# Projection and matched context as three float32r products, in a pipeline turned by one stage

**Trace summary.** How to read it: one execution, slowest core, us unless ns; L and a number is a source line. 1 busy time by engine, 2 the same in 40 slices (tenths; PEclk the granted TensorE clock), 3 DMA queues, 4 the chain that set the end, 5 groups by cost and what they waited for, 6 DMA issues and landing times.

```text
span 259.4 us, 5162 instructions
## 1 busy us (share of the span) xinstructions
PE 229.9 (89%) x1373; PEld 197.5 (76%) x1373; DVE 163.8 (63%) x506; ACT 127.0 (49%) x309; POOL 119.1 (46%) x172
## 2 busy tenths in 40 slices
PE   7688999999993599359989999999999999999981
PEld 7577788898882387148878888888888888887871
DVE  1558877687644353429997756565666656574875
ACT  2256777775520360035532656566565656564320
POOL 1968987545877277710240133434343433434400
PEclk9999999999997599858999999999999999999999
DMA  6999900000222124322400243343434332019855
GB/s 178 273 406 406 384 10 3 0 0 3 82 104 103 44 82 144 124 102 68 125 18 21 61 128 101 106 113 94 115 86 122 92 104 83 24 45 299 253 214 226
DMA packets 18115, 32.05 MB, mean 124 GB/s; under 512 B 3030, under 2 KB 9307, under 8 KB 18088
## 3 DMA queue, kind: packets, MB, share of 16 engines
q1 hardware_dynamic: 14160, 22.42, 27.2%
q0 software_dynamic: 3408, 8.46, 8.7%
q10 hardware_dynamic: 520, 0.84, 0.9%
HBM read 19.95 MB, written 12.67 MB: 126 GB/s over the span
## 4 chain that ended last, share of the span: by engine, by line
PE 66%; DVE 13%; issue 9%; ACT 5%; another core or an unknown queue 3%; DMA 2%; POOL 1%; DVEq 0%; ACTq 0%; POOLq 0%
PE bank L931 42%; PE bank L1049 3%; PE bank L1136 3%; PE bank L1056 3%; PE bank L987 3%; PE bank L1156 3%; DVE ew_lo L237 2%; DVE acc L635 2%; DMA acc<-in_x 2%; DVE act_lo L603 2%; ACT s_in L466 2%; DVE st L641 2%; PE bank L1008 1%; PE bank L1006 1%
## 5 line engine op out<-in xcount | busy, mean ns | idle before, releaser
L418 POOL DMA_INDIRECT parts<-y_out,dst x39 | 39.1, 1002 | 70.8 <-DVE dst L858 67.2
L864 DVE TENSOR_TENSOR act<-act,bank 128x256 f32<-128x256 f32 x39 | 16.4, 421 | 34.3 <-issue 25.0
L390 POOL DMA_INDIRECT rows<-hrows,slot x32 | 32.0, 1000 | 10.9 <-issue 10.0
L554 ACT ACTIVATE act<-bank 128x256 f32<-128x256 f32 x39 | 15.0, 385 | 37.0 <-PE bank L931 37.0
L931 PE MATMUL bank<-ew_hi,m_xt_hi 128*128 x78 | 30.9, 396 | 0.0
L931 PE MATMUL bank<-ew_hi,m_xt_lo 128*128 x78 | 30.8, 395 | 0.0
L931 PE MATMUL bank<-ew_lo,m_xt_hi 128*128 x78 | 30.7, 394 | 0.0
L655 DVE TENSOR_TENSOR act<-act,bank 128x512 f32<-128x512 f32 x16 | 10.9, 684 | 25.6 <-remote 14.5
L430 ACT ACTIVATE act_hi<-act 128x512 fp32r<-128x512 f32 x16 | 10.1, 632 | 31.3 <-DVE act L655 18.2
L931 PE MATMUL bank<-ew_hi,act_hi 128*128 x78 | 25.2, 323 | 0.2 <-DVE act_lo L603 0.2
L931 PE MATMUL bank<-ew_hi,act_lo 128*128 x78 | 21.9, 281 | 0.0
(11 more groups left out here) (164 smaller groups left out, 630.1 us busy)
## 6 DMA issues: line engine op xcount, KB each, us to landing
ew_raw<-in_chunks SPq DMA_DIRECT2D x12, 512.0 KB, 10.8
hrows<-rows SPq DMA_DIRECT2D x39, 130.0 KB, 2.1
acc<-in_x SPq DMA_DIRECT2D x8, 256.0 KB, 4.7
low_buf<-parts SPq DMA_DIRECT2D x4, 512.0 KB
high_buf<-parts SPq DMA_DIRECT2D x4, 512.0 KB, 5.5
sw_raw<-in_chunks SPq DMA_DIRECT2D x3, 512.0 KB, 7.7
out<-acc SPq DMA_DIRECT2D x3, 512.0 KB, 2.6
rows<-pad_rows SPq DMA_DIRECT2D x9, 130.0 KB
```

The lines of the kernel that those rows point to most:

```text
L390: pool.indirect_dma_start(out=rows, out_offset=bass.IndirectOffsetOnAxis(ap=slot[:, h, k, i:i + 1], axis=0), in_=hrows[:, HT * h + i, :], ...
L418: pool.indirect_dma_start(out=parts, out_offset=bass.IndirectOffsetOnAxis(ap=dst[:, t:t + 1], axis=0), in_=y_out[:, t % SLOTS, :], in_offs ...
L554: a.activation(act[:, p, 0:I], M_H[p][:, 0:I], ACT.Silu).then_inc(s["m_sil"], 1)
L864: TT(act[:, p, 0:I], act[:, p, 0:I], M_H[p][:, I:2 * I], ALU.mult).then_inc(s["m_prod"], 1)
```

**Timings so far.**

| | before |
|---|---|
| device time, median of 3 | 259.99 us (259.25 to 261.15) |
| profiled execution, time / span | 261.08 us / 259.4 us |
| PE busy | 229.9 us (89%), 1373 matmuls |
| DVE busy | 163.8 us (63%) |
| ACT busy | 127.0 us (49%) |
| POOL busy | 119.1 us (46%) |
| mean granted TensorE clock | 0.959 of full speed |

**Reference program.**

```python
# x: 2 x 1024 x 256, ctx: 2 x 77 x 256, W: 256 x 256, 8 experts, top 2
def matched(x, y, y_mask, W, b):
    x_proj, y_proj = relu(x @ W.T + b), relu(y @ W.T + b)
    scores = where(y_mask[:, None, :], -inf, x_proj @ y_proj^T)
    return softmax(scores) @ y

def ffn(h):
    shared = (silu(h @ gate_w) * (h @ up_w)) @ down_w           # inner width 512
    top_logits, top_idx = top_k(h @ w_router, 2)
    w = softmax(top_logits)
    moe = sum over k of w[k] * ((silu(h @ fc1[e][:, :256]) * (h @ fc1[e][:, 256:])) @ fc2[e]),  e = top_idx[k]
    return moe + shared

x = x + tanh(g_xattn) * matched(layernorm(x), ctx, mask, W, b)
x = x + tanh(g_ffn)   * ffn(layernorm(x))
```

**Change tried.** Projection and matched context become three products each: `mm3` on W, the turned rows, the exponentials and the context, each cut into high (ScalarE) and low (VectorE). In the stage loop TensorE turns the rows of a stage one stage ahead, and multiplies the matched context one stage later. The first group's rows are normalized by VectorE in place of GpSimd. The first choice of the router's first half stands inside the last stage, and its weights are computed on VectorE. The shared units are issued as gate and up apart, between the last turns and routers. The rank of the second half is spread between the gate matmuls of unit 5. Five weight chunks that VectorE cut in both parts get their high part from ScalarE and their low part from GpSimd, between the scatters. The allocation of the new tiles, the names of semaphores, the first group's normalization, the weighing and the places where only a name or a wait follows are left out here; `matched`'s and `project`'s low parts are `turn_e` and `turn_x` of VectorE, a subtraction each.

```diff
...
@@ -394,22 +385,38 @@
 
             done = 0
             for t in range(NG):
-                if t in (1, 2, 3):
-                    rstd_first(2 * t, 2 * t + 2)
-                if 2 <= t + 1 < NG:
-                    norm_first(t + 1)
+                if t == 0:
+                    rstd_first(2, 4)
+                if t + 2 < NG:
+                    norm_first(t + 2)
+                if t == 1:
+                    rstd_first(4, 6)
                 if 0 <= t - 2:
                     rstd_second(t - 2)
-                for i in range(done, done + chunks_at(t)):
+                if t in (3, 4):
+                    rstd_first(t + 3, t + 4)
+                for i in range(done, done + chunks_at(t - 1)):
                     cut_lo(pool, i)
-                done += chunks_at(t)
+                done += chunks_at(t - 1)
+            for i in range(done, IN_A):
+                cut_lo(pool, i)
+            weight_fields(0)
+            scatter(0, 0, 1)
             rstd_second(NG - 2)
-            weigh_first()
-            weight_fields(0)
+            scatter(0, 1, 3)
             rstd_second(NG - 1)
-            scatter(0)
+            scatter(0, 3, 8)
+            cut_lo(pool, MID[0])
+            scatter(0, 8, 12)
+            cut_lo(pool, MID[1])
+            scatter(0, 12, 2 * HT)
+            cut_lo(pool, MID[2])
             weight_fields(1)
-            scatter(1)
+            scatter(1, 0, 6)
+            cut_lo(pool, MID[3])
+            scatter(1, 6, 11)
+            cut_lo(pool, MID[4])
+            scatter(1, 11, 2 * HT)
             for i in LAST:
                 cut_lo(pool, i)
             for t in range(N_TILES):
...
@@ -519,28 +537,29 @@
             norm_second(NG - 3)
             turn_h(NG - 3)
             softmax_exp(NG - 1)
+            copy_eT(NG - 1)
+            weight_tanh(0)
             silu(0)
-            copy_eT(NG - 1)
 
             norm_second(NG - 2)
-            turn_h(NG - 2)
-            weight_tanh(0)
             silu(1)
             silu_hi(0)
+            turn_h(NG - 2)
+            silu_hi(1)
 
             norm_second(NG - 1)
             silu(2)
-            silu_hi(1)
             turn_h(NG - 1)
             silu_hi(2)
-            i = BY_DVE.stop
+            i = IN_A
             for n in range(3, U0 - 1):
                 if n == 5:
                     weight_tanh(1)
                 silu(n)
-                for i in range(i, min(i + 2, CHUNKS)):
-                    cut_hi(i)
-                i = min(i + 1, CHUNKS)
+                more = 3 if n < 8 else 2
+                for j in range(i, i + more):
+                    cut_hi(j)
+                i += more
                 silu_hi(n)
 
             def m_x(t, p):
...
@@ -730,58 +769,63 @@
                 v.tensor_copy(slot[:, h], slotf[:]).then_inc(s["slots"], 1)
 
             def cut_later(u):
-                mine = range(BY_DVE.stop, LAST.start)
+                mine = [i for i in range(IN_A, CHUNKS) if i not in MID + LAST]
                 first = sum(m for w, m in LATER.items() if w < u)
                 for i in mine[first:first + LATER.get(u, 0)]:
                     cut_lo(v, i)
-                    after(v, "chunk_lv", len(BY_DVE) + mine.index(i) + 1)
-
-            def cut_both(i):
-                v.wait_ge(chunk_in[i // 2], 16)
-                raw_, hi_, _ = chunk_bufs(i)
-                v.tensor_copy(hi_, raw_).then_inc(s["chunk_hv"], 1)
-                after(v, "chunk_hv", BY_DVE.index(i) + 1)
-                cut_lo(v, i)
-
-            for t in range(NG):
+                    after(v, "chunk_lv", mine.index(i) + 1)
+
+            after(v, "y_h", 1)
+            lo(y_lo[:], y_raw[:], y_hi[:], "y_l")
+            after(v, "mask_b", 1)
+            turn_x(1)
+            for t in range(1, NG):
+                softmax_in(t - 1)
+                if 2 <= t:
+                    residual(t - 2)
                 if 0 <= t - 2:
-                    residual(t - 2)
                     stats_second(t - 2)
-                if 0 <= t - 1:
-                    if t == 1:
-                        after(v, "mask_b", 1)
-                    softmax_in(t - 1)
-                if t in (0, 1, 2):
-                    stats_first(2 * t + 2)
-                    stats_first(2 * t + 3)
-                if 0 <= t - 3:
-                    cut_both(BY_DVE[t - 3])
-                if 0 <= t - 1:
-                    softmax_out(t - 1)
+                if t == 1:
+                    stats_first(4)
+                if t == NG - 1:
+                    after(v, "const_c", 7)
+                    read_logits(0)
+                softmax_out(t - 1)
+                if t == 1:
+                    stats_first(5)
+                if t == 4:
+                    stats_first(7)
+                if t <= 2:
+                    turn_x(t + 1)
+                if t == NG - 1:
+                    first_choice(0)
+                turn_e(t - 1)
+                if t == 3:
+                    stats_first(6)
+                if 3 <= t < NG - 1:
+                    turn_x(t + 1)
                 if 0 <= t - 3:
                     turn_h(t - 3)
 
-            after(v, "const_c", 7)
-            read_logits(0)
+            softmax_in(NG - 1)
+            second_choice(0)
+            weigh(0)
+            turn_e(NG - 1)
+            turn_h(NG - 3)
+            slots(0, bank[7])
             residual(NG - 2)
             stats_second(NG - 2)
-            softmax_in(NG - 1)
-            turn_h(NG - 3)
-            first_choice(0)
-            second_choice(0)
             softmax_out(NG - 1)
+            product(0)
 
             residual(NG - 1)
             stats_second(NG - 1)
-            slots(0, bank[7])
+            product_lo(0)
+            product(1)
             turn_h(NG - 2)
-            product(0)
-            product_lo(0)
-
-            product(1)
             product_lo(1)
+            product(2)
             turn_h(NG - 1)
-            product(2)
             product_lo(2)
 
             read_logits(1)
...
@@ -933,20 +977,18 @@
                         i += 1
                 return ins
 
-            after(pe, "const_i", 2)
-            for _ in range(14):
-                pe.matmul(bank[2][:, 0:P], ident[:], ident[:], start=True, stop=True)
-            pe.wait_ge(wt_in, 16)
-            pe.wait_ge(yT_in, 16)
-            for o in range(K):
-                for k in range(K):
-                    ins = pe.matmul(bank[7][:, o * B * J:(o + 1) * B * J], wt[:, k, o * P:o * P + P], yT[:, k, :],
-                                    start=k == 0, stop=k == K - 1)
-            ins.then_inc(s["yp_ps"], 1)
+            def project_context():
+                pe.wait_ge(wt_in, 16)
+                pe.wait_ge(yT_in, 16)
+                for o in range(K):
+                    for k in range(K):
+                        ins = pe.matmul(bank[7][:, o * B * J:(o + 1) * B * J], wt[:, k, o * P:o * P + P], yT[:, k, :],
+                                        start=k == 0, stop=k == K - 1)
+                ins.then_inc(s["yp_ps"], 1)
 
             def turn_x(g):
                 after(pe, "xn_ready", GT * (g + 1))
-                after(pe, "xt", g)
+                after(pe, "xt_l", g)
                 for k in range(K):
                     for j in range(GT):
                         ins = pe.transpose(bank[0][:, k * GN + j * P:k * GN + j * P + P],
@@ -954,13 +996,12 @@
                 ins.then_inc(s["xt_ps"], 1)
 
             def project(g):
-                after(pe, "xt", g + 1)
+                after(pe, "wt_l", 1)
+                after(pe, "xt_l", g + 1)
                 after(pe, "xp", K * g)
                 for o in range(K):
-                    for k in range(K):
-                        ins = pe.matmul(BP[o][:, 0:GN], wt[:, k, o * P:o * P + P], xt[g % 2][:, k, :],
-                                        start=k == 0, stop=k == K - 1)
-                    ins.then_inc(s["xp_ps"], 1)
+                    mm3(BP[o][:, 0:GN], lambda k: both(wt_hi, wt_lo, full_, k, slice(o * P, o * P + P)),
+                        lambda k: both(xt_hi[g % 2], xt_lo[g % 2], full_, k, full_), K).then_inc(s["xp_ps"], 1)
 
             def scores(g):
                 after(pe, "xp", K * (g + 1))
@@ -974,18 +1015,20 @@
 
             def turn_e(g):
                 after(pe, "sc_exp", GT * (g + 1))
-                after(pe, "eT", g)
+                after(pe, "eT_l", g)
                 for j in range(GT):
                     ins = pe.transpose(bank[3][0:J, j * P:(j + 1) * P], s_in[g % 2][:, j, :], ident[:])
                 ins.then_inc(s["eT_ps"], 1)
 
             def matched(g):
-                after(pe, "eT", g + 1)
+                after(pe, "y_l", 1)
+                after(pe, "eT_l", g + 1)
                 after(pe, "resid", GT * g)
                 b = batch_of(g)
                 for j in range(GT):
-                    ins = pe.matmul(bank[4][:, j * D:j * D + D], eT[g % 2][:, j * P:j * P + P], y_sb_[:, b, :],
```

(198 more changed lines are left out.)

43 lines of the change are left out of this document (13 added, 30 removed).

**Outcome.** The edit saved 5.7% of the run time.

| | before | after |
|---|---|---|
| device time, median | 259.71 us (4 runs) | 245.75 us (4 runs, 244.42 to 246.38) |
| ratio | | 0.9426 (95% interval 0.9388 to 0.9465) |
| profiled execution, time / span | 261.08 / 259.4 us | 244.42 / 242.7 us |
| PE busy | 229.9 us (89%) | 222.6 us (92%) |
| DVE busy | 163.8 us (63%) | 174.8 us (72%) |

A forecast was written before the change was run, and what follows sets the result against it. The prediction took TensorE to bound the kernel where the change acts most. From 260.0 us it subtracted 7.5 (three products), 1.5 (turned pipeline) and 2.5 (spread rank), giving 248.5 us, range 242 to 256 us.

The forecast's parts named there:

- 9.0 us for the first part: Stage pipeline, projection and matched context: 7.5 us saved by three products, 1.5 us by turning the pipeline one stage.
- 2.5 us for the holes: Second half's rank, 79.0 to 88.1 us: spreading it among gate matmuls may partly cover issue waits, gaining only 2.5 us.
- the scatters would go on holding the engines up: Later holes in the time of the scatters: all 32 scatters are kept, so only 2.5 us gain was counted.
- the strongest counter-case: Scatters stretched by five GpSimd subtractions: two more 7.96 us holes outweigh 11.5 us gained, about 264.4 us; slower given 0.05.
- spreading the rank would partly cover the first hole: Second half's rank, 79.0 to 88.1 us: issue waits perhaps partly covered when spread among gate matmuls; 2.5 us gained.
- three products save TensorE 0.9 us a stage: Eight-stage pipeline: projection falls from 15.9 to 11.5 us, matched context from 8.9 to 5.8, together 7.5 us.
- another 1.5 us on the turned pipeline: First stages: turning the pipeline by one stage should recover 1.5 us of exposed waits for other engines.

**Why the time was right and its reasons were not.**

The forecast was 248.5 us (242 to 256) and the time is 245.75 us. It was made up of 9.0 us for the first part and 2.5 us for the holes. Measured, the first part brought about 1 us and the holes about 14, so the sum came out near the time by luck.

**The main cause is the pauses between the scatters, worth about 14 us.** In the kernel before, GpSimd issued its sixteen scatters of a half one behind the other, one each 1.28 us. Far into such a stream the other three engines nearly stood still, until one to three microseconds behind its last scatter, which ended at 85.5 us: TensorE was busy 1.76 of 9.10 us between 79.0 and 88.1 us, and VectorE waited 12.3 us in the same situation when the stream was put back. The change sets five subtractions of GpSimd among the scatters. With only such passes added to the kernel before, on idle buffers, the time fell to 246.75 us (ratio 0.9459); nothing else differed, so this isolates the pauses. With the changed kernel's scatters put back in one stream and the five subtractions behind them, it rose to 260.04 us (0.9955). That agrees, though up to 3.3 us of it can come from the new place of the subtractions, which stretched a VectorE operation.

**The step that the scatters would go on holding the engines up, because all 32 of them stay, was wrong.** The forecast saw that the holes fall in the time of the scatters. It then counted scatters where the unbroken stream was what mattered, and counted the five added subtractions as a risk of longer holes, by which the strongest counter-case reached 264.4 us. They were the cure: with two added passes of 1.07 us, one in the middle of each half, the kernel before took 249.29 us (251.53 us by all five runs); with five passes of about 0.2 us it took 257.24 us.

**The step that spreading the rank would partly cover the first hole, worth 2.5 us, was wrong in its cause.** In the kernel before, the rank spread alone gave 260.29 us (ratio 0.9991). In the changed kernel, the rank put back in one block gave 245.27 us (0.9408), against 245.75 us (0.9426) with it spread. The rank matmuls only stood where the hole opened.

**The step that three products save TensorE 0.9 us a stage was right for a steady stage, and its sum of 7.5 us did not reach the end.** The scores of two consecutive late stages started 5.94 us apart before (35.74 and 41.68 us) and 5.04 us apart after (38.56 and 43.60 us; the stage ahead of it took 5.47 us). VectorE kept up, busy 4.18 us in a window of 5.00 us. At the seventh group's scores the lead was 4.0 us (47.61 against 43.60 us), where six stages at 0.9 us and the lead of 0.6 us at the first scores (13.79 against 13.18 us) would have made 6.0 us; from the fourth to the fifth scores the changed kernel took longer than the one before (6.64 against 5.93 us). At the gate of unit 3, 1.1 us of lead was left (70.43 against 69.34 us).

**The step that put another 1.5 us on the turned pipeline, and let the whole lead pass on, left out what follows the last stage.** The lead was 0.6 us at the first scores and 3.4 us at the fourth (29.81 against 26.45 us); three stages at 0.9 us account for 2.7 us of it, so little is left for the turning, which no run shows alone. The first choice and its weights now stand on VectorE ahead of the last residuals, and the factors of the second layernorm stand on GpSimd behind its first scatters. The chain from 54.2 to 66.2 us runs over VectorE's slots (56.0 us), the first scatter (57.2 us), the factors of the seventh group (58.5 to 60.2 us), two more scatters and those of the eighth (63.2 to 65.1 us). TensorE was busy 12.67 of 15.10 us from 54.2 to 69.3 us, where it had no idle time between 52.3 and 70.4 us before (length, busy us and count of TensorE, its weight loads, VectorE, ScalarE and GpSimd, clock, DMA share, GB/s):

```profile
52.30:70.40 18.10, 18.10 (x119) 15.75 (x120) 13.87 (x43) 11.08 (x23) 10.48 (x21) 1.00 0.07 23
```

That this order costs the lead is read from the trace; no run moved the factors ahead of the scatters. Everything but the pauses together is worth about 1 us: 1.2 us by the ratio 0.9955 (0.9926 to 0.9984) of the changed kernel with one stream, and 0.9 us by the ratios 0.9459 and 0.9426 of the two kernels with pauses, the one before and the changed one.

**The clock followed.** In the first hole, with TensorE mostly idle, the granted clock was 0.62 on average, between the levels of 1.2 and 2.4 GHz, and the first six gate matmuls behind it took 2.77 us, where six took 1.37 us at 2.4 GHz ahead of it. In the changed kernel the clock is full from 73.5 to 93 us. It fell later: TensorE was busy 0.42 of 3.39 us from 115.4 us on, and the twelve products at 118.79 us behind that, at a granted clock of 0.54, took 2.72 us, where they took 1.67 us before. What the clock gives is contained in the 14 us.

**What stays open is what the stream holds up inside the chip.** The DMA engines were at a mean busy share of 0.24 between 79.0 and 88.1 us, and at 0.30 from 70.4 to 79.0 us, where TensorE was busy 8.52 of 8.60 us; so it is not their mean load. The engines stop at waits whose releaser the profile calls remote, and TensorE also between matmuls that wait for nothing. The Trainium skill ("Runtime: NRT & Kernel Launch", section "Instruction fetch mechanics") says that each engine's instructions arrive in blocks of 16 KiB by a DMA queue of its own. The trace agrees on the size for one of its two instruction queues (13 packets, 0.21 MB); the other moved packets of half that (14, 0.11 MB). Between 60 and 122 us these queues have packets at about 61, 78, 89, 118.5 and 122 us in the kernel before, none inside the holes from 79.5 to 87.9 and from 98 to 114 us. The one at 89 us starts between 88.6 and 88.8 us, when ScalarE (87.2 us), TensorE (87.9 us) and VectorE (88.1 us) were already at work again. So no block seen in the trace ended the first hole, and what did is not shown.

**What to carry to other kernels.**

Where GpSimd issues a long run of indirect scatters, look at the other engines late in that run: if they wait for "remote" or "issue" and go on shortly after it ends, try breaking the run up. Here other GpSimd work of about one microsecond between every four to eight scatters took the long holes away, even work of no use; with eights alone one of 5.21 us was left in the trace. A hole that lies at one group of instructions need not come from it: move the instructions alone, and the suspected neighbour alone, before the cause is named. And a saving on the bounding engine counts only as far as the next stretch bound by another engine, so follow the lead at two or three marks down to the end.

**What was not expected of the hardware.**

The stream of scatters above is the first thing. The second: VectorE's subtraction becomes far slower beside one of GpSimd. In the changed kernel, VectorE's 128 x 512 subtraction of a chunk takes 0.69 us in the median of fifteen and 4.49 us at most. VectorE's and GpSimd's timelines around two operations of VectorE:

```profile
78.33 2.21 DVE L244 TENSOR_TENSOR ew_lo<-ew_raw,ew_hi 128x512 fp32r<-128x512 f32 x1
...
104.27 1.66 DVE L696 SCALAR_TENSOR_TENSOR acc<-bank,tg,acc 128x256 f32<-128x256 f32 x4
```

```profile
78.66 1.32 POOL L244 TENSOR_TENSOR ew_lo<-ew_raw,ew_hi 128x512 fp32r<-128x512 f32 x1
...
104.77 1.31 POOL L244 TENSOR_TENSOR ew_lo<-ew_raw,ew_hi 128x512 fp32r<-128x512 f32 x1
```

The subtraction with both inputs in SBUF takes 2.21 us beside GpSimd's 1.32 us. The four additions with one input in PSUM take 1.66 us beside such a subtraction, and 1.65 us at 83.65 us with none beside them. Behind the scatters, three of VectorE's take 5.93 us beside three of GpSimd's in 3.75 us; the long one of these, 4.50 us on the chain, stands ahead of the last products of the shared units. The Trainium skill ("SBUF — State Buffer", section "SBUF: two separate sides") says that the two engines share a pair of ports as an exclusive lock, that a VectorE operation with two SBUF inputs needs it against a GpSimd operation that reads SBUF, and that whichever starts first keeps it. On the exclusion the trace agrees: the excess of 1.5 us is about the length of GpSimd's operation. On the order it does not show the same: by the profile VectorE's started first, at 78.33 against 78.66 us, and was the one that grew; as spans on GpSimd are rough in this profile, the order stays open. So a pause filled with GpSimd subtractions has a price on VectorE.
